# Group rstd of batch 0 ahead of the weight splits, ctx sums of batch 2 in another bank, and an output addition without one wait

## The edit

On GpSimd, `rstd_group(0)` moves ahead of the eight low parts of the first weight chunk; it stood behind the fifth. The ctx sums of batch 2 go to the second half of bank 5 instead of the first half of bank 3, and TensorE's wait ahead of them is for `finish(0, 0)` instead of `finish(0, 1)`. Since bank 5 also holds scores of batch 2, `center_s(2, t)` waits until both score tiles are scaled. GpSimd's `add(0, 0)` no longer waits until VectorE has made all low parts of batch 2's ctx columns.

```diff
         def c_row_bank(b):
-            if early(b):
-                return bank[4 if b else 2][:, C:2 * C]
-            return bank[3 if is_batch(b, 2) else 2][:, 0:C]
+            if is_batch(b, 0, 1, 2):
+                return bank[(2, 4, 5)[b]][:, C:2 * C]
+            return bank[2][:, 0:C]
...
+            rstd_group(0)
             half_low(0, 0)
-            half_low(0, 1, 1)
-            rstd_group(0)
-            half_low(0, 1, KH - 1, 1)
+            half_low(0, 1)
...
-            pool.wait_ge(cd_lo_ready, split_count(2, 2, 2))
             add(0, 0)
...
-                dve.wait_ge(s_scaled_ready, count(T, b, t + 1))
+                dve.wait_ge(s_scaled_ready, count(T, b, T if is_batch(b, 2) else t + 1))
...
             first_chunk(1, 0)
-            pe.wait_ge(banks_read, banks_read_by(0, 1))
+            pe.wait_ge(banks_read, banks_read_by(0, 0))
             ctx_rows(2)
             next_gram(2)
```

## The program it belongs to

```python
xn = layernorm(x)                                # over 1024
t = Wt @ ctx;  p = Wp @ xn;  g = Wg @ ctx
att = sum over each group of 32 rows of p * g
y = blockdiag(Wz) @ (att * t)                    # 8 groups
yn = groupnorm(y) * gn_w + gn_b + ctx
x = x + tanh(g_xattn) * yn
h = layernorm(x)
base = h @ W_base.T + b_base
experts: top 2 of 8 by softmax(h @ W_router.T); rank 16
out = x + tanh(g_ffn) * (base + lora(h, experts))
```

## Where the time went without the edit

| quantity | before |
|---|---|
| device time, median of 3 | 385.32 us (384.88 to 385.51) |
| the profiled execution: time, span | 385.49 us, 383.7 us |
| TensorE busy (share of the span) | 367.0 us (96%) |
| VectorE busy | 244.2 us (64%) |
| ScalarE busy | 169.9 us (44%) |
| GpSimd busy | 178.8 us (47%) |
| mean granted clock of TensorE | 0.981 |

### Its profile

The page is one execution under the profiler, slowest core; times in us unless marked ns, Lnnn a source line. Parts: engine busy times, 40 slices in busy tenths (PEclk is TensorE's granted clock), DMA queues, the critical chain, the costliest instruction groups (busy, mean ns, idle before and its releaser), DMA issues.

```text
span 383.7 us, 6246 instructions
## 1 busy us (share of the span) xinstructions
PE 367.0 (96%) x2146; PEld 347.3 (91%) x2146; DVE 244.2 (64%) x722; ACT 169.9 (44%) x283; POOL 178.8 (47%) x114
## 2 busy tenths in 40 slices
PE   8995899985999999999999999999999999999996
PEld 8673689975999989999899999999899999999996
DVE  1374989896568775766767665767667664562501
ACT  1553768521373456452582346552583352043030
POOL 0129399327440686237740685336840583032511
PEclk9999699996999999999999999999999999999999
DMA  8999902211471346031831237031731301001102
GB/s 284 353 388 382 371 12 109 62 49 56 141 244 56 112 166 219 1 123 42 272 110 58 106 119 263 0 109 55 257 125 55 109 14 44 0 2 55 56 0 109
DMA packets 20867, 48.80 MB, mean 127 GB/s; under 512 B 2161, under 2 KB 6385, under 8 KB 20849
## 3 DMA queue, kind: packets, MB, share of 16 engines
q1 hardware_dynamic: 20528, 48.54, 36.0%
q10 hardware_dynamic: 320, 0.03, 0.1%
HBM read 40.18 MB, written 8.39 MB: 127 GB/s over the span
## 4 chain that ended last, share of the span: by engine, by line
PE 69%; POOL 11%; DVE 6%; DMA 4%; SPq 3%; ACT 3%; issue 3%; DVEq 0%; POOLq 0%; ACTq 0%
PE bank L1172 52%; PE bank L1182 8%; POOL w_ext_lo L509 6%; PE bank L1288 5%; PE bank L1258 3%; DMA w_ext_raw<-in_w_ext_t 3%; DVE x L933 1%; DVE x_stats L939 1%; POOL cd_lo L480 1%; ACT y L625 1%; PE bank L1228 1%; ACT w_ext_hi L665 1%; DMA out<-fin 1%; POOL x_rstd L469 1%; DVE x_stats L808 1%
## 5 line engine op out<-in xcount | busy, mean ns | idle before, releaser
L1172 PE MATMUL bank<-w_ext_hi,xt_hi 128*128 128x384 f32 (+1 forms) x384 | 132.1, 344 | 0.2 <-DVE xt_lo L953 0.2
L1172 PE MATMUL bank<-w_ext_lo,xt_hi 128*128 128x384 f32 (+1 forms) x384 | 129.3, 337 | 0.0
L1172 PE MATMUL bank<-w_ext_hi,xt_lo 128*128 128x384 f32 (+1 forms) x384 | 129.2, 336 | 0.0
L1172 PEld LDWEIGHTS bank<-w_ext_hi,xt_hi 128*128 128x128 f32 x384 | 72.4, 189 | 1.3 <-DVE xt_lo L953 0.5
L1172 PEld LDWEIGHTS bank<-w_ext_hi,xt_lo 128*128 128x128 f32 x384 | 72.2, 188 | 0.5 <-issue 0.2
L1172 PEld LDWEIGHTS bank<-w_ext_lo,xt_hi 128*128 128x128 f32 x384 | 72.1, 188 | 0.0
L503 POOL TENSOR_TENSOR fin<-fin,resid 128x1024 f32<-128x1024 f32 x15 | 35.9, 2394 | 33.0 <-ACT fin L651 19.8
L651 ACT ACTIVATE fin<-bank,fin_shift,fin_scale 128x384 f32<-128x384 f32 (+1 forms) x45 | 25.4, 633 | 40.1 <-PE bank L1288 25.7
L480 POOL TENSOR_TENSOR cd_lo<-cd_raw,cd_hi 128x1024 fp32r<-128x1024 f32 x10 | 23.8, 2402 | 25.9 <-ACT cd_hi L595 25.9
L625 ACT ACTIVATE y<-x,x_neg_mean 128x1024 f32<-128x1024 f32 x16 | 18.4, 1152 | 36.2 <-DVE x_var L946 35.5
L497 POOL TENSOR_TENSOR resid<-x,tf_bias 128x1024 f32<-128x1024 f32 x14 | 33.3, 2400 | 0.5
(11 more groups left out here) (140 smaller groups left out, 701.3 us busy)
## 6 DMA issues: line engine op xcount, KB each, us to landing
out<-fin SPq DMA_DIRECT2D x15, 512.0 KB, 3.0
cd_raw<-in_ctx_cols SPq DMA_DIRECT2D x14, 512.0 KB, 6.7
xd_raw<-in_x_cols SPq DMA_DIRECT2D x14, 512.0 KB, 7.5
cs_raw<-in_ctx SPq DMA_DIRECT2D x14, 512.0 KB, 5.0
x_w<-in_x SPq DMA_DIRECT2D x14, 512.0 KB, 3.3
w_ext_raw<-in_w_ext_t SPq DMA_DIRECT2D x4, 768.0 KB, 13.6
w_ext_raw<-in_w_ext_t SPq DMA_DIRECT2D x2, 784.0 KB, 12.8
cd_first<-in_ctx_cols SPq DMA_DIRECT2D x4, 256.0 KB, 4.2
```

Of the source, the lines that this page charges most:

```text
L1172: last = nc.tensor.matmul(dst, w_at(weights[a], k), m_at(moving[c], k), start=(k == 0 and (a, c) == PARTS[0]), stop=(k == steps - 1 and (a ...
```

## Forecast, written ahead of the run

The prediction took TensorE to bound the kernel nearly everywhere after the loads. Its terms, 6 + 8.4 - 2 = 12.4 us saved, gave 372.9 us, range 370.5 to 377.

## Timing with the edit

Faster: a run takes 3.0% less time than it did.

The changed kernel took 372.91 us (median of 4, 372.34 to 376.13) against 385.10 us on the same chip (median of 4): ratio 0.9699, 95% interval 0.9643 to 0.9755. That is 12.2 us less. The profiled execution is the slowest of the four, 376.13 us with a span of 374.3 us.

A forecast was written before the change was run, and what follows sets the result against it.

The forecast's parts named there:

- First stop: TensorE's 5.4 us wait at the first transposes: moving batch 0's rstd ahead of GpSimd's subtractions was to save 6 us.
- Second stop: TensorE's wait at batch 2's ctx sums: removing it was to save 5.7 us plus 2.7 us of low clock.
- The credit to the bank: At batch 2's ctx sums: an earlier-freed bank spares the products the addition, store and eviction chain; 5.7 us with earlier addition.
- The 2 us taken off for new waits: Batch 2 reaches VectorE about 8 us earlier relative to its preparation; TensorE waits for ctx low parts and centred scores.
- the strongest rival: TensorE stops again, longer, at ctx low parts and splits, clock falling as before: 386.5 us; no separate chance given.
- VectorE slowed by GpSimd: GpSimd's additions slow VectorE's two-input operations; counted within the 2 us taken off, with no size of its own.

## Afterwards

### Why the prediction was right in its time, and where its steps were not

The main cause is shown: two stops of TensorE, 5.4 us ahead of batch 0's first transposes and 5.7 us ahead of batch 2's ctx sums, are gone but for 0.6 us of the first, and with them the low granted clock behind each (0.61 and 0.72 of full speed before, 1.00 after). Both stops came from GpSimd's queue: the small group rstd of batch 0 stood behind long subtractions, and the addition that completes the first output tile stood behind a wait for results that it doesn't read. The rstd moved forward alone gave 5.3 us, the addition without its wait alone 7.5 us; both together, without the new bank, 385.15 - 372.92 = 12.2 us, the same as the whole change.

- **First stop, forecast 6 us.** The mechanism was right: the rstd had its input and stood behind 5.88 us of subtractions. The size was a little too large, 5.3 us instead of 6. The forecast itself said that not all of 5.4 us of waiting and 2.4 us of low clock could be kept, because GpSimd's weight splits, which batch 0's feed-forward needs, are what TensorE waits for next; it put their move forward at 6 us. With the rstd alone moved they ended 5.2 us earlier (62.39 instead of 67.58 us), and that is about what the kernel gained. The rstd itself had begun 6.25 us earlier, but it took 1.69 us at its new place and 0.69 us at the old one, so VectorE got it only 5.25 us earlier; why it took longer is open. TensorE's wait for their end grew from 0.4 to 0.9 us, which alone would prove little, as with only the bank moved it was 0.9 us too; ahead of it 0.6 us of the stop were left, for ScalarE's centred rows, and waits of 0.9 and 0.5 us appeared for VectorE's centred scores and low parts.
- **Second stop, forecast 8.4 us before what was taken off.** 5.7 us of waiting and 2.7 us of low clock. With the addition alone 7.5 us came out by the medians; in the traces the first product behind batch 2's scores began 8.1 us earlier (91.94 instead of 100.04 us), so little of it is lost. That the clock is a cost by itself was tested: with both stops kept and TensorE filled with matmuls that nothing reads, the clock stayed at 1.00 and the kernel took 382.25 instead of 384.52 us, and the scores behind the second stop took 2.4 us less. Behind the first stop the clock gave 0.6 us at most, as TensorE next had to wait for the end of GpSimd's weight splits.
- **The credit to the bank missed.** The prediction put the release of the ctx sums first of all on the bank that an earlier eviction frees. The new bank alone does remove the stop (378.87 us), but the addition alone does it better (377.63 us), and with the addition free no gain from the bank can be seen: 372.92 us without it, 372.91 us with it. The trace of the kernel before held the reason. There the addition waited in GpSimd's queue until 83.69 us, 13.22 us long, for VectorE's low parts, which it doesn't read; without this wait it starts at about 71 us, the store and the second eviction follow, and the old bank is free 1.9 us before TensorE asks. Where only the bank was moved, the late addition still ran beside a VectorE sum that then took 1.99 instead of 1.29 us, and TensorE stood still 0.7 us longer for the low parts behind it. The prediction mentioned the earlier addition in half a sentence and didn't work out that it suffices.
- **The 2 us taken off for new waits missed their place.** The forecast expected the new waits behind the second stop, where batch 2 reaches VectorE earlier relative to its preparation. There TensorE stood still for 0.16 us in the changed kernel and 0.18 us with the addition alone. New waits did come, but behind the first stop. Nor did TensorE merely stop later and longer, as the strongest rival had it: in the profiled execution of the changed kernel the longest wait was 2.5 us, without the new bank 0.9 us, and the clock stayed at 1.00. The two gains were put too high by 6 - 5.3 = 0.7 us and 8.4 - 7.5 = 0.9 us, and the two edits together gave 0.6 us less than the 12.8 us of both alone; the 2 us taken off for waits at another place made up for that. So the total, 12.4 us forecast and 12.2 us measured, agrees better than its terms, which is in part luck.
- **VectorE slowed by GpSimd: right in kind, larger than thought in one execution.** The profiled execution of the changed kernel, the slowest at 376.13 us, has TensorE's waits of 1.5 us for VectorE's `hct_lo` and 2.5 us for its `xt_lo`, and one VectorE operation ahead of them took 7.32 us that took 1.62 us in the trace of the run without the new bank. That trace, at 373.31 us, has neither of the two waits. With that operation done before the run of GpSimd's subtractions, the two waits were gone too, and four executions took 372.12 to 372.48 us. That such a collision stands behind the spread of all executions is argued from these three traces; the medians don't show it.

### What to carry to other kernels

Where a queue serves several customers, look for a tiny operation whose input is ready and that stands behind long ones, and for a wait in the queue that the next operation doesn't need; the price of such a stop on TensorE is the wait and the low clock behind it, as far as the next limit allows. When two edits aim at the same stop, follow the chain of each alone, from its first start to its last end, before crediting both: here one line was enough, and the other edit added nothing. And before counting a gain in full, find what stops the engine next.

### What the runs showed of the hardware that was not expected

In one execution a VectorE operation on two SBUF tensors was held through a whole run of GpSimd operations, not only through one. Timeline of the changed kernel, GpSimd and VectorE from 52 to 62 us:

```profile
52.63 4.92 POOL L509 TENSOR_TENSOR w_ext_lo<-w_ext_raw,w_ext_hi 128x384 fp32r<-128x384 f32 x5
53.66 7.32 DVE L827 SCALAR_TENSOR_TENSOR x_w<-cs_raw,tg,x_w 128x1024 f32<-128x1024 f32 x1
57.51 2.39 POOL L532 TENSOR_TENSOR b_up_lo<-b_up_raw,b_up_hi 128x1024 fp32r<-128x1024 f32 x1
```

The VectorE operation ended 1.1 us after GpSimd's last, at 60.98 against 59.90 us, and GpSimd's five took 4.92 us, 0.98 us each, no more than the shortest of their kind in the trace (0.99 us). The same place in the run without the new bank:

```profile
52.88 6.89 POOL L509 TENSOR_TENSOR w_ext_lo<-w_ext_raw,w_ext_hi 128x384 fp32r<-128x384 f32 x5
...
54.34 1.62 DVE L827 SCALAR_TENSOR_TENSOR x_w<-cs_raw,tg,x_w 128x1024 f32<-128x1024 f32 x1
55.89 2.04 DVE L837 TENSOR_TENSOR resid<-x,tf_bias 128x1024 f32<-128x1024 f32 x1
```

Here VectorE came in between and GpSimd's five took 6.89 us. The Trainium skill, in "SBUF — State Buffer", section "SBUF: two separate sides", says that VectorE operations with two SBUF inputs and GpSimd operations that read SBUF share a port pair that one of them holds for a whole instruction while the other blocks. The traces fit this: the VectorE operation ended only after GpSimd's last one, and GpSimd's five took 2.0 us longer where VectorE came in between. The 7.32 us further show that the one that waits need not get its turn when the next instruction of the other begins.
